# Row counts of transfers, and the order of loads between two passes, in a graph-attention and expert kernel

### Which function is being tuned?

```python
h = layernorm(x)
kv_in = concat([h[src], edge_attr])             # 20000 x 640
k, v = mlp_k(kv_in), mlp_v(kv_in)               # W1, layernorm, relu, W2
q = mlp_q(h)
logits = sum(q[dst] * k, per head) / sqrt(32)   # 16 heads
alpha = softmax of logits over the edges of one dst
out = segment_sum(alpha * v, dst)
x = x + mlp_o(concat([out, h])) + h
z = layernorm(x)
route = argmax(z @ Ws + bs)
x = x + prob_max * expert[route](z)             # W1, gelu, W2
```

### What was edited?

Transfers of 125 rows of nodes (x, the query, `h_part`) are issued as one of 112 rows and one of 13. The sums are read as 128 rows, three more than are used. Between the nets, the first four loads of h are issued before the load of the logits instead of after it; TensorE does four products of h instead of two before it turns the ends of the segments, and ScalarE takes seven results instead of six before the exponentials. Semaphore counts follow.

```diff
+NODE_PARTS = (slice(0, 112), slice(112, NODE_ROWS))
...
             def load_x(n):
-                sp.dma_start(x[:, n, :], w["x"][n * R:(n + 1) * R, :]).then_inc(x_in[n], 16)
+                for part in NODE_PARTS:
+                    sp.dma_start(x[part, n, :], w["x"][n * R + part.start:n * R + part.stop, :]).then_inc(x_in[n], 16)
...
-                sp.dma_start(dram.query[n * R:(n + 1) * R, :], q_row[n % 2][:, :]).then_inc(q_stored[n % 2], 16)
+                for part in NODE_PARTS:
+                    sp.dma_start(dram.query[n * R + part.start:n * R + part.stop, :], q_row[n % 2][part, :]).then_inc(q_stored[n % 2], 16)
...
             def between():
+                for n in range(SUPER):
+                    load_hT(n)
                 for t in range(SUPER):
                     sp.wait_ge(out_done[t], 16 * SUPERS)
                 sp.dma_start(place, dram.logits.rearrange("(p j) f -> p j f", p=P)).then_inc(place_in, 16)
-                for n in range(SUPER):
-                    load_hT(n)
...
-                for n in range(6):
+                for n in range(7):
                     take_part(n)
...
-                for n in range(6, T):
+                for n in range(7, T):
                     take_part(n)
...
-                for n in range(2):
+                for n in range(4):
                     part_of_h(n)
...
-                part_of_h(2)
+                part_of_h(4)
...
-                for n in range(3, T):
+                for n in range(5, T):
                     part_of_h(n)
...
-        sums = [m.sb(f"sums{b}", [R, SUM_TABLES, SUM_W]) for b in range(SUM_SLOTS)]
+        sums = [m.sb(f"sums{b}", [P, SUM_TABLES, SUM_W]) for b in range(SUM_SLOTS)]
...
-                    sp.dma_start(sums[b][:, t, :], dram.sums[t][n * R:(n + 1) * R, :]).then_inc(sums_in[b], 16)
+                    sp.dma_start(sums[b][:, t, :], dram.sums[t][n * R:n * R + P, :]).then_inc(sums_in[b], 16)
...
-                act.dma_start(base[b][:, :], dram.h_part[n * R:(n + 1) * R, :]).then_inc(base_in[b], 16)
+                for part in NODE_PARTS:
+                    act.dma_start(base[b][part, :], dram.h_part[n * R + part.start:n * R + part.stop, :]).then_inc(base_in[b], 16)
...
-                act.dma_start(x[n % X_SLOTS][:, :], w["x"][n * R:(n + 1) * R, :]).then_inc(x_in[n % X_SLOTS], 16)
+                for part in NODE_PARTS:
+                    act.dma_start(x[n % X_SLOTS][part, :], w["x"][n * R + part.start:n * R + part.stop, :]).then_inc(x_in[n % X_SLOTS], 16)
```

### What does the profiler show before the change?

The page is one execution under the profiler, slowest core; times in us unless marked ns, Lnnn a source line. Parts: engine busy times, 40 slices in busy tenths (PEclk is TensorE's granted clock), DMA queues, the critical chain, the costliest instruction groups (busy, mean ns, idle before and its releaser), DMA issues. The chain is left out here.

```text
span 2046.8 us, 36143 instructions
## 1 busy us (share of the span) xinstructions
PE 1849.1 (90%) x8866; PEld 1428.7 (70%) x8866; DVE 1427.8 (70%) x3439; ACT 1163.4 (57%) x2243; POOL 1211.3 (59%) x1084
## 2 busy tenths in 40 slices
PE   3799949999999999998899999999999999558777
PEld 2567737888888888886378888888888887424444
DVE  6643337887888888887667778777777877347633
ACT  5323336666666666685166677677667666234322
POOL 0000036777777777776058888888888887433244
PEclk9887879999999999999899999999999999879889
DMA  6113358666666666665456777777777778636142
GB/s 178 44 53 109 103 135 250 195 198 201 204 209 194 190 198 194 201 204 175 147 109 133 152 149 136 145 154 145 138 148 154 140 139 184 134 139 207 69 141 95
DMA packets 214986, 316.91 MB, mean 155 GB/s; under 512 B 61730, under 2 KB 119298, under 8 KB 214535
## 3 DMA queue, kind: packets, MB, share of 16 engines
q0 software_dynamic: 77472, 191.50, 38.1%
q1 hardware_dynamic: 129230, 114.60, 20.1%
q10 hardware_dynamic: 8216, 10.01, 1.5%
HBM read 219.71 MB, written 97.71 MB: 155 GB/s over the span
## 5 line engine op out<-in xcount | busy, mean ns | idle before, releaser
L1684 PE MATMUL edges_pL<-edges_w_hi,edges_hid_hi 128*128 128x512 f32 x1280 | 528.3, 413 | 4.3 <-DVE edges_hid_lo L1423 4.3
L1686 PE MATMUL edges_pL<-edges_w_hi,edges_hid_lo 128*128 128x512 f32 x1280 | 507.6, 397 | 0.0
L1685 PE MATMUL edges_pL<-edges_w_lo,edges_hid_hi 128*128 128x512 f32 x1280 | 506.7, 396 | 0.0
L1145 POOL DMA_INDIRECT edges_table<-first_layer_k,edges_src_at x160 | 158.8, 992 | 336.8 <-DMA edges_src_at<-keep_src_i 278.0
L1179 POOL DMA_INDIRECT sums<-edges_wide,edges_out_at x160 | 273.3, 1708 | 80.2 <-issue 28.2
L1686 PEld LDWEIGHTS edges_pL<-edges_w_hi,edges_hid_lo 128*128 128x128 f32 x1280 | 241.5, 189 | 58.2
L1684 PEld LDWEIGHTS edges_pL<-edges_w_hi,edges_hid_hi 128*128 128x128 f32 x1280 | 241.4, 189 | 53.7 <-DVE edges_hid_lo L1423 4.1
L1685 PEld LDWEIGHTS edges_pL<-edges_w_lo,edges_hid_hi 128*128 128x128 f32 x1280 | 242.8, 190 | 48.0
L1423 DVE TENSOR_TENSOR edges_hid_lo<-edges_hid,edges_hid_hi 128x1024 fp32r<-128x1024 f32 x160 | 196.0, 1225 | 80.8 <-ACT edges_hid_hi L1271 80.4
L1394 DVE TENSOR_TENSOR edges_first<-edges_pF,edges_table 128x512 f32<-128x512 f32 x320 | 218.8, 684 | 41.2 <-PE edges_pF L1656 21.2
L1241 ACT ACTIVATE edges_square<-edges_first 128x512 bf16<-128x512 f32 x320 | 200.3, 626 | 55.1 <-DVE edges_first L1394 54.0
(11 more groups left out here) (407 smaller groups left out, 3517.9 us busy)
## 6 DMA issues: line engine op xcount, KB each, us to landing
edges_drow<-dst_rows SPq DMA_DIRECT2D x80, 256.0 KB
keep_ef<-in_edge_attr SPq DMA_DIRECT2D x80, 250.0 KB
tokens<-edges_clear SPq DMA_DIRECT2D x40, 262.0 KB
tokens<-edges_clear SPq DMA_DIRECT2D x40, 260.0 KB
sums<-prep_zero SPq DMA_DIRECT2D x2, 2992.0 KB, 13.0
outp_sums<-sums SPq DMA_DIRECT2D x20, 265.6 KB
late_room<-in_L_ffn_W SPq DMA_DIRECT2D x8, 512.0 KB, 12.0
tokens_w<-in_L_ffn_W SPq DMA_DIRECT2D x8, 512.0 KB, 16.9
```

The lines of the kernel that those rows point to most:

```text
L1145: pool.indirect_dma_start(out=table[s][:, t, :], out_offset=None, in_=dram.table["kv".index(net)], in_offset=bass.IndirectOffsetOnAxis(ap= ...
L1684: pe.matmul(pL[t % 2][:, :], hi, w2_hi[:, c, :], start=(c == 0), stop=False)
L1685: pe.matmul(pL[t % 2][:, :], hi, w2_lo[:, c, :], start=False, stop=False)
L1686: mm = pe.matmul(pL[t % 2][:, :], lo, w2_hi[:, c, :], start=False, stop=(c == KC - 1))
```

### How fast was the old version?

| what | value |
|---|---|
| median of 3 (lowest to highest) | 2049.51 us (2048.77 to 2053.2) |
| the profiled execution's own time | 2048.54 us |
| its span | 2046.8 us |
| TensorE matmul busy | 1849.1 us, 90% |
| VectorE, ScalarE, GpSimd busy | 70%, 57%, 59% |
| transfers hT to memory, 128 rows, 250 KB, issue to landing | 4.3 us |
| transfers hT from memory, 128 rows, 250 KB, issue to landing | 4.8 us |

### What was predicted before the run?

The prediction took the kernel as bound by TensorE in the two edge passes, with the change acting in three gaps where TensorE waits; 7 + 9 + 3 + 1 = 20 us from 2049.5 gave 2030 us, range 2018 to 2042.

### Faster or slower?

Change in run time: -0.81%.

The kernel with the change took 2033.77 us (median of 4, 2028.0 to 2037.88) against 2049.14 us (2048.14 to 2053.2) beside it: ratio 0.9919, 95% interval 0.9890 to 0.9949, so 10 to 23 us less. The forecast was 2030 us. The profiled execution was the quickest of the four, with a span of 2026.1 us.

What follows compares the result with a forecast made beforehand.

Steps and rivals of the forecast that it cites:

- The sums: Start of the node output: third tile of sums 8 to 13 us earlier, limited by base and x loads; net minus 9 us.
- The extra issues of ScalarE: Node output: split loads cost ScalarE about twenty more issues of some 0.3 us, partly hidden, within the net minus 9 us.
- The stretch between the nets: Between the nets: products of h start 7.5 us earlier, value net near 1017 instead of 1024.54, limited by exponentials; minus 7 us.
- The last store of the query: End of preparation, between the last query store and the edge stage: a store spread better saves about 3 us.
- The loads of x at the start: Start of the kernel: the changed loads of x give 1 us.
- The way to a slower kernel: 13-row transfers cost what they save, extra issues delay ScalarE each round, value net waits anyway: 2054 us; slower 0.03.

### Why was the prediction right in direction and near in size, and which terms were off?

The forecast was 20 us less, from four terms; measured were 15.4 us less, and 14.0 us less when it was measured again, by medians. The four terms came out as about 8, 5, 1.4 and 0 us where 9, 7, 3 and 1 were counted: all of them smaller, so no miss made up for another.

**The main cause is the start of the node output: about half of the gain.** With the loads of that stage changed alone (sums as 128 rows, base and x as 112 and 13; base is the part of the output net that was stored in `h_part`) the kernel took 2041.57 against 2049.44 us, ratio 0.9961 (0.9946 to 0.9976), and the stage 148.1 us against 157.8. Before, the sums, base and x, all of 125 rows, went through a few transfer engines that they shared. The last two figures of each row below are the mean busy share of the core's 16 transfer engines and GB/s, at the start of the node output: before, with sums of 127 rows (from 29 us into the stage on), and after the change.

```profile
1790.00:1820.00 30.00, 7.84 (x21) 4.13 (x22) 7.99 (x36) 4.12 (x8) 8.19 (x6) 0.61 0.33 127
```

```profile
1810.00:1840.00 30.00, 6.57 (x12) 2.82 (x12) 1.33 (x5) 1.29 (x2) 2.73 (x2) 0.61 0.07 26
```

```profile
1780.00:1795.00 15.00, 7.44 (x16) 3.49 (x16) 7.85 (x31) 1.55 (x3) 9.65 (x8) 0.58 1.05 306
```

The share counts a little too much, since it reads 1.05 after the change. Measured by that, 0.33 is five engines of sixteen, though sums, base and x were all under way, and 0.07 is one. The times say the same. Sums of 127 rows took 21.7 us per tile of 552.7 KB, 25.5 KB per us. Five such engines move 127 KB per us: two sums of 125 rows (544 KB) then take 4.3 us, and with base and x (256 KB each) 8.3 us. Both are what the traces show: 8.3 us between tiles before, 4.3 to 4.5 us with base and x split. The Trainium skill, DMA: Bandwidth & Descriptors, section "Why a DMA increments its semaphore by 16 and not by 1", says that such a transfer, issued by SyncE or ScalarE, runs on the largest number of engines up to 16 that divides its row counts, the lowest-numbered ones, and on one for 127 partitions; the shares and the times of 125, 127 and 128 rows agree with it.

- *The sums, counted at minus 9 us net.* The forecast was that sums of 128 rows land in 4.3 to 4.8 us where two of 125 rows took 8 to 11 us a tile, so that the third tile comes 8 to 13 us earlier. The size was near (8 us by time; the stage is 9.7 to 12.0 us shorter in three traces), and the third tile came 13.4 us earlier. The step that failed is the price of the sums: the 8 to 11 us were read as the time of two transfers of sums. They are the time of all four, sums, base and x. The forecast did name base and x as a limit, but counted splitting them only as a cost in issues. With the sums alone changed, VectorE waited 7.37 us for base and the stage was only 3.7 us shorter; with base and x (and the transfers of preparation) split and the sums left at 125 rows it was no shorter. So the size came near in part by luck: the change also contained the splits, and without them most of it doesn't come.
- *The extra issues of ScalarE, counted inside these 9 us as about twenty of 0.3 us, partly hidden.* A pair of issues took about 0.8 us where a single one took about 0.3, so each extra one cost about 0.5 us. VectorE's waits for ScalarE's square root in a tile's first layernorm rose from 2.7 to 7.0 us over the ten rounds. How much of that reached the end of the stage isn't shown; with the loads of the stage changed alone its first tile was 12.4 us ahead and the stage 9.7 us shorter.
- *The stretch between the nets, counted at minus 7 us.* The forecast was that TensorE's products of h, no longer held by the load of the logits, start about 7.5 us sooner, as soon as the low half of the bias b1 is ready, and that this lead is kept. The mechanism was as forecast: the first product of h starts 10.5 us into the stretch instead of 17.5, just behind the low half of b1 (its wait fell from 9.81 to 2.88 us), and the stretch fell from 65.2 to 57.5 us. The step that failed is keeping all of it. The forecast named the exponentials as a bound, but set no price on them. The gather of exponentials led the value net by 5.24 us before and by 0.85 us after, ScalarE then waits 2.64 us for them, and the value pass grew from 760.5 to 765.2 us. The gather itself wasn't fixed, as the forecast had it: it starts 56.7 to 58.6 us into the stretch in three traces with the new order, and 59.9 to 60.1 us in five without. With only this order changed the kernel's ratio was 0.9974 (0.9957 to 0.9991), 5.3 us, or 4.5 us by medians. Only part of the value pass's extra 2.8 us (mean of three traces against five) can be tied to that wait; the rest stays open.
- *The last store of the query, split so that it spreads better, counted at 3 us.* From its issue to the next stage it took 5.5 us in every trace that has it split, and 6.6 to 6.9 us in the five that haven't: 1.4 us against the kernel before.
- *The loads of x at the start, split, counted at 1 us.* Not seen. The first product of the query net came at 36.17, 36.72 and 37.74 us in three traces with the split, and at 36.05 to 36.88 us in five without.
- *The way to a slower kernel: 13-row transfers that cost as much as they save, and more issues.* It did not come about: the splits alone gave a ratio of 0.9986 (0.9972 to 0.9999).

The first trace after the change overstates the gain: 20.7 us of span. Its preparation was 7.4 us shorter, and a second trace of the same kernel shows 274.2 us, 1.1 us shorter than before. In one window of 25 us there the granted clock was 1.00 instead of 0.86 and TensorE ran 166 products instead of 137. The eight traces fall into two groups by that window, whatever the kernel: with 1.00 preparation took 267.9, 269.4, 269.4 and 271.3 us, three of them with the preparation of the kernel before, and with 0.86 it took 273.3 to 275.3 us. Why the clock differed isn't shown by these runs.

### What carries over to other kernels?

Look at the row count of every transfer before looking at its size: at the start of the node output the transfers ran at 306 GB/s with 128 rows (and 112 and 13), at 127 GB/s with 125 and at 26 GB/s with 127, and reading three spare rows, or issuing 112 and 13, was enough. Change all transfers that share a stage together, since here the slow ones held the same few engines, and the wait only moved from the sums to base. When a stretch is shortened on one engine, work out the lead of every other input of what follows, here the gathered exponentials, and count only what that lead allows.

### What did the runs show of the hardware that was not expected?

- 127 rows were far worse than 125: the node output took 325.0 us with sums of 127 rows against 157.8 with 125 rows and 154.1 with 128, with the same loads of base and x. One transfer engine of sixteen was at work (a share of 0.07, 26 GB/s).
- An issue can hold its engine for long. With the sums at 128 rows and x still at 125, single issues of x kept ScalarE for 4.49 and 6.01 us, where the first of the stage took 0.28 us; with all loads of the stage changed no issue of x took over 1.01 us.
- The length of preparation, which is the same program in the kernel before and in four of the experiments, was 275.3, 274.9, 271.3, 269.4 and 269.4 us in their traces. A difference of a few us in one trace of such a stage says nothing of a change. The last store of the query does, since its 5.5 us are the same in all three traces of a split store and below the 6.6 to 6.9 us of all others.
